# Gated cross-attention with a routed expert layer: a centred gate, a reordered end of the attention, and two evictions and the gates' tanh moved at its start

## The chip, the core and the metric

The kernel runs on one core of one Trainium2 chip. The core has five engines with a queue each: TensorE (PE, with its weight loads shown as PEld), VectorE (DVE), ScalarE (ACT), GpSimd (POOL) and SyncE (SP, which here only issues DMAs). The time is that of the device, in microseconds (us), for one execution; the reported one is the median of several runs.

## What is computed

The reference is one block of a transformer: layer norm without weights, cross-attention with 16 heads of 64 over 128 context rows per batch, a gated residual, a second layer norm, and a routed expert layer (8 experts, the best two of each token, 1024 places per expert), again with a gate.

```python
x = x + jnp.tanh(g_xattn[0]) * _L0_xattn_ref(_layernorm(x), ctx_768, Wq, Wk, Wv, Wo, bo)   # x: 32 x 128 x 256
x = x + jnp.tanh(g_ffn[0]) * _L0_ffn_ref(_layernorm(x), gate_w, fc1_w, fc1_b, fc2_w, fc2_b)
# in the expert layer:
logits = xf @ gate_w.T                      # 4096 x 8
topv, topi = jax.lax.top_k(softmax(logits), 2)
gates = topv / sum(topv)
loc = place of the token among those of its expert (first choices before second ones)
h = relu(de @ fc1_w[e].T + fc1_b); eo = h @ fc2_w[e] + fc2_b     # de: the rows dispatched to expert e
```

## The kernel before, in words

The 4096 tokens go through two phases. **Phase one** (`attention`) takes 8 groups of 4 batches (512 tokens). A group is 8 steps, one per pair of heads, 64 steps in all; `u` counts steps, `g` groups and `j` the step in its group. Every fp32 product is split into a high and a low float32r part, three matmuls for one. A step on PE transposes the probabilities of step u-2, computes queries, the keys of step u+1 and the values of step u+2, the scores of step u, and the values weighed by the probabilities of step u-2. ACT evicts queries, keys and values and makes the exponentials; DVE finds the maxima, scales and evicts the probabilities, and makes the low halves. All orders are written out by hand, with a semaphore for each dependence.

At fixed steps of a group, `MISC` puts work of the group before it in between: at j=2 the output projection (`O0`, `O1`, 96 matmuls) and on DVE the residual `x1` and its statistics, at j=3 on DVE the normalised rows `xn2` (inside `packed`), at j=4 their transposes (`XA`, `XB`), at j=5 the gate's logits (`LG`) and on DVE `route_masks` (top two, masks), at j=6 the running counts (`PR`), at j=7 the places (`route_slots`). POOL then writes the rows to the expert buffer `disp` in HBM by 8 indirect DMAs (`dispatch`). The last group has no next group to hide in: `finish` on each engine does all of that in one line, in two halves of two batches.

At the start, POOL splits the second halves of all weights into high and low parts, one after another (wv, wq, wk, wo), and only then makes the `rstd` that DVE needs to normalise the next group's input (at u=2). The first two value blocks are evicted by DVE (`first_values`), between low halves of the weights; ACT makes the tanh of the two gates before its first query eviction, and DVE multiplies the output bias by it (`bias_o`).

**Phase two** (`experts`) runs 16 half-experts of 512 rows. SP loads the rows of a half from `disp`; PE transposes them, runs the first and the second layer; POOL adds the results into the output by indirect DMAs. `wait_warm` puts idle matmuls on PE in front of the point where the first rows have to arrive. The weights of expert 0 are loaded and split during phase one: their high halves by ACT, the low halves by two DVE subtractions of 128x2048, which signal `s_e0_lo`.

## Time and profile before

| | us |
|---|---|
| median of 3 runs | 1006.28 (1002.22 to 1009.27) |
| the profiled execution | 1000.94 |
| its span, first to last instruction | 999.2 |

| engine | busy us | share of the span |
|---|---|---|
| PE | 948.6 | 95% |
| DVE | 676.1 | 68% |
| ACT | 504.9 | 51% |
| POOL | 279.5 | 28% |

The times further down are counted from the span's start. Phase one ends with the last matmul of the output projection at about 587 us; phase two's first matmul on dispatched rows is a transpose at 619 us. A row of the timeline gives start, duration, engine, line, operation, what is written and read, and in brackets how long the engine had been idle and what ended that. A busy PE is not a PE at its peak: the granted clock (1.00 or 0.50 of 2.4 GHz) says at which level it ran.

### The profile page before, as it was taken

How to read it: one execution, taken by the hardware profiler on the slowest of the kernel's cores; microseconds unless marked ns; L12 is line 12 of the kernel's file. 1: busy time of each engine (PE TensorE's matmuls, PEld its weight loads, DVE VectorE, ACT ScalarE, POOL GpSimd, SP SyncE). 2: the span in 40 equal slices, each digit the busy share in tenths (PEclk: the TensorE clock that was granted, in tenths of full speed). 3: DMA queues.
4: the chain of work that ended last, by engine and by line, in shares of the span. 5: the costliest groups of instructions: out<-in, count | busy, mean ns of one | idle time of the engine just before them, and what ended most of it. 6: DMA issues, size and time to landing. Idle time of an engine off the chain costs nothing.

```text
span 999.2 us, 18904 instructions
## 1 busy us (share of the span) xinstructions
PE 948.6 (95%) x7158; PEld 830.8 (83%) x7158; DVE 676.1 (68%) x1533; ACT 504.9 (51%) x1564; POOL 279.5 (28%) x295
## 2 busy tenths in 40 slices
PE   7799999999999999999999876999999999999996
PEld 5587888888879879878888674999999999999995
DVE  5668677786786886886767842757575665657572
ACT  3567466564673763674656520535354443535352
POOL 5803025024034052141041123132222222232322
PEclk8989999999999999999999987999999999999999
DMA  9096003011020030021011014353443424252531
GB/s 255 20 299 195 22 2 107 23 45 63 23 85 31 15 101 28 2 85 44 1 44 43 23 41 121 88 145 76 114 112 64 127 49 127 49 129 51 142 58 22
DMA packets 63097, 76.60 MB, mean 77 GB/s; under 512 B 6033, under 2 KB 55096, under 8 KB 63008
## 3 DMA queue, kind: packets, MB, share of 16 engines
q1 hardware_dynamic: 50720, 59.18, 19.6%
q0 software_dynamic: 12288, 16.23, 8.7%
q8 instruction: 57, 0.93, 0.4%
q14 instruction: 32, 0.26, 0.1%
HBM read 46.52 MB, written 29.49 MB: 76 GB/s over the span
## 4 chain that ended last, share of the span: by engine, by line
PE 74%; ACT 9%; DVE 8%; POOL 3%; DMA 2%; issue 2%; SPq 1%; POOLq 0%; DVEq 0%
PE down L1157 6%; PE down L1158 6%; PE down L1156 6%; PE up L1142 6%; PE up L1143 6%; PE up L1144 6%; ACT probs_odd L693 4%; PE out_bank L524 4%; PE probT L511 4%; PE score L536 4%; ACT work L693 2%; PE query_bank L457 2%; PE query_bank L455 2%; PE query_bank L456 2%; PE rT L1126 2%
## 5 line engine op out<-in xcount | busy, mean ns | idle before, releaser
L1098 POOL DMA_INDIRECT out_dram<-eo,index x64 | 99.0, 1547 | 281.0 <-ACT eo L1200 250.2
L1192 ACT ACTIVATE hid<-up,b 128x512 f32<-128x512 f32 x128 | 88.3, 690 | 84.1 <-PE up L1144 84.1
L693 ACT ACTIVATE work<-score,negmax 128x128 f32<-128x128 f32 x256 | 91.4, 383 | 38.1 <-DVE negmax L872 38.1
L693 ACT ACTIVATE probs_odd<-score,negmax 128x128 f32<-128x128 f32 x256 | 91.3, 383 | 37.2 <-DVE negmax L872 37.2
L664 ACT ACTIVATE k_sb<-key_bank 128x512 f32<-128x512 f32 x64 | 38.8, 606 | 133.4 <-PE key_bank L480 133.4
L397 POOL DMA_INDIRECT disp<-packed,slots x64 | 66.6, 1041 | 138.1 <-DVE slots L863 103.7
L872 DVE TENSOR_REDUCE negmax<-score 128x4 f32<-128x512 f32 x128 | 82.0, 682 | 15.8 <-PE score L536 14.9
L1200 ACT ACTIVATE eo<-eo_raw,gate 128x256 f32<-128x256 f32 x64 | 30.8, 505 | 121.2 <-DVE eo_raw L1262 121.2
L1253 DVE TENSOR_TENSOR hid_l<-hid,hid_h 128x512 fp32r<-128x512 f32 x128 | 88.6, 692 | 4.4
L880 DVE COPY pT<-probT 128x512 f32<-128x512 f32 x128 | 82.2, 683 | 10.0 <-PE probT L511 9.9
L1262 DVE TENSOR_TENSOR eo_raw<-down,b 128x256 f32<-128x256 f32 x64 | 25.7, 423 | 85.3 <-PE down L1158 85.3
L536 PEld LDWEIGHTS score<-k_sb,q_sb 64*128 64x128 f32 x1024 | 68.0, 192 | 17.2 <-ACT q_sb L664 15.2
L536 PE MATMUL score<-k_sb,q_sb 64*128 64x128 f32 x1024 | 70.7, 278 | 11.9 <-ACT q_sb L664 11.9
L1251 DVE CAST hid_h<-hid 128x512 fp32r<-128x512 f32 x128 | 55.9, 437 | 32.2 <-ACT hid L1192 31.6
L524 PE MATMUL out_bank<-pT,v_sb 128*64 128x128 f32 x1008 | 70.4, 283 | 3.7 <-DVE aT_l L764 1.9
L1156 PE MATMUL down<-w_split,hid_h 128*128 128x256 f32 x256 | 72.1, 282 | 0.0
L1156 PE MATMUL down<-w_h,hid_h 128*128 128x256 f32 x256 | 72.0, 281 | 0.0
L1158 PE MATMUL down<-w_split,hid_l 128*128 128x256 f32 x256 | 71.5, 279 | 0.0
L1157 PE MATMUL down<-w_split,hid_h 128*128 128x256 f32 x256 | 71.5, 279 | 0.0
L1157 PE MATMUL down<-w_l,hid_h 128*128 128x256 f32 x256 | 71.3, 279 | 0.0
L1158 PE MATMUL down<-w_h,hid_l 128*128 128x256 f32 x256 | 71.3, 279 | 0.0
L524 PEld LDWEIGHTS out_bank<-pT,v_sb 128*64 128x64 f32 x1008 | 54.9, 139 | 12.0 <-DVE xT_l L764 3.1
(231 smaller groups left out, 2789.3 us busy)
## 6 DMA issues: line engine op xcount, KB each, us to landing
rows<-disp SPq DMA_DIRECT2D x18, 516.0 KB, 5.3
w_raw<-fc1T_dram SPq DMA_DIRECT2D x9, 1024.0 KB, 8.5
w_raw<-fc_dram SPq DMA_DIRECT2D x9, 1024.0 KB, 11.0
disp<-fixed SPq DMA_DIRECT2D x1, 8256.0 KB, 33.7
rows<-x_dram SPq DMA_DIRECT2D x16, 512.0 KB, 5.0
out_dram<-rows SPq DMA_DIRECT2D x8, 512.0 KB, 2.9
c_raw<-ctxT_dram SPq DMA_DIRECT2D x8, 256.0 KB, 4.5
c_raw<-ctxT_dram SPq DMA_DIRECT2D x16, 128.0 KB, 4.7
```

The lines of the kernel that those rows point to most:

```text
L397: pool.indirect_dma_start(out=disp[:, :], out_offset=bass.IndirectOffsetOnAxis(ap=slots[:, j, b:b + 1], axis=0), in_=packed[:, b, :], in_o ...
L524: last = mm(bank[hh * DH:(hh + 1) * DH, b * P:(b + 1) * P], v_sb[:, j // 4, b, cols], pT[:, hh, b * P:(b + 1) * P], start=True, stop=True)
L536: last = mm(score[hh][:, t], q_sb[r, t], k_sb[u % 2][r, t], start=True, stop=True)
L693: last = nc.scalar.activation(probs[w % 2][:, c, :], score[hh][:, b * P:(b + 1) * P], ACT.Exp, bias=negmax[:, w % 2, c:c + 1], accum_out=s ...
L872: V.tensor_reduce(negmax[:, w % 2, hh * GB:(hh + 1) * GB], score[hh][:, :].rearrange("p (i k) -> p i k", i=GB), axis=AX, op=ALU.max, negat ...
L880: V.tensor_copy(pT[:, hh, :], probT[hh][:, :]).then_inc(pt_done, 1)
L1098: pool.indirect_dma_start(out=out_rows[:, :], out_offset=bass.IndirectOffsetOnAxis(ap=index[half][:, i:i + 1], axis=0), in_=eo[half][:, i, ...
L1156: mm(o, hid_h[:, k, t], w2_h[par][:, k, :], start=(k == 0), stop=False)
L1157: mm(o, hid_h[:, k, t], w2_l[par][:, k, :], start=False, stop=False)
L1158: last = mm(o, hid_l[:, k, t], w2_h[par][:, k, :], start=False, stop=(k == HK - 1))
L1192: nc.scalar.activation(hid[m % 2][:, :], up[m % 2][:, :], ACT.Relu, bias=b1[par][:, m:m + 1]).then_inc(s_hid, 1)
L1253: V.tensor_tensor(hid_l[:, m, :], hid[m % 2][:, :], hid_h[:, m, :].bitcast(f32), ALU.subtract).then_inc(s_hid_split, 1)
```

## The change

- **Centred gate.** A new item `GC` at u=5 sums the gate's columns on PE, and DVE subtracts their mean from `gate_sb`, once. The logits are then taken from `x1` itself, not from `xn2`: the transposes `XA` and `XB` read `x1` and wait for it alone. The logits lack the factor rstd, which changes no order; `gate_logits` multiplies the difference of the top two by it. `xn2` is still made, for the rows that are dispatched.
- **End of phase one.** The projection of the last group is cut into pairs of heads (`project_pairs`) in four banks and put between the last two attention steps. Statistics of the four batches are made at once; `xn2` is made behind the masks; the low halves of expert 0's first weights move from before the residual to behind `first`. 70 idle matmuls stand behind the counts, where there were 40.
- **Start of phase one.** The first two value blocks are evicted by ACT, right behind the high halves of the key weights. The tanh moves behind step 1 on ACT, the bias product into step 4 on DVE.
- **Phase two.** 96 bytes are left free in front of `rows_1`.

```diff
+    if g == 0:
+        return ["GC"] if j == 5 else []
...
-        store(NG - 1, NG + 1)
+        store(NG - 1, NG)
...
+            pool.wait_ge(s_xn2_ready, g)
             pool.wait_ge(s_gexp, g)
...
             elif kind in ("XA", "XB"):
-                pe.wait_ge(s_xn2_ready, g)
+                pe.wait_ge(s_o_done, 2 * g)
...
+                    last = nc.tensor.transpose(bank[:, b * P:(b + 1) * P], x1[:, b, k * P:(k + 1) * P], ident[:, :])
...
+            elif kind == "GC":
+                pe.wait_ge(s_small_in, 64)
+                mm(bank[:, 0:E], ones[:, :], gate_sb[:, 0, :], start=True, stop=False)
+                mm(bank[:, 0:E], ones[:, :], gate_sb[:, 1, :], start=False, stop=True).then_inc(s_gc_ready, 1)
...
+            def project_pairs(pairs, batches):
+
+                for j in pairs:
+                    pe.wait_ge(s_at_split, STEPS - NP + j + 1)
+                    for b in batches:
+                        o, t = last_bank(b)[:, 0:D], slice(b * P, (b + 1) * P)
+                        mm(o, aT_h[:, j, t], wo_h[:, j, :], start=(j == 0), stop=False)
+                        mm(o, aT_h[:, j, t], wo_l[:, j, :], start=False, stop=False)
+                        last = mm(o, aT_l[:, j, t], wo_h[:, j, :], start=False, stop=(j == NP - 1))
+                        if j == NP - 1 and b % 2 == 1:
+                            last.then_inc(s_o_ready, 1)
+
             transpose_probs(STEPS - 2)
+            pe.wait_ge(s_v_done, STEPS)
+            project_pairs((0, 1), (0, 2))
             pe.wait_ge(s_at_split, STEPS - 2)
             weigh_values(STEPS - 2)
+            project_pairs((2, 3, 4), (0, 2))
             transpose_probs(STEPS - 1)
+            pe.wait_ge(s_exp, 16 * NG)
+            project_pairs((0, 1, 2, 3), (1, 3))
             weigh_values(STEPS - 1)
-            project_out(query_bank, NG, 0)
-            project_out(value_bank, NG, 2)
+            project_pairs((5,), (0, 2))
+            project_pairs((4, 5), (1, 3))
+            project_pairs((6, 7), range(GB))
...
-            wait_warm(40)
+            wait_warm(70)
...
-        act.wait_ge(s_small_in, 64)
-        nc.scalar.activation(tanh_g[:, :], tanh_g[:, :], ACT.Tanh).then_inc(s_tanh, 1)
+        for b, bank in enumerate((value_bank, key_bank)):
+            act.wait_ge(s_v_ready, b + 1)
+            high(v_sb[:, 0, b, :], bank[:, :]).then_inc(s_v_done, 1)
...
-        first_values(0, value_bank)
         dve.wait_ge(s_w_hi, 3)
         low_kv(wk_raw[0], wk_l, wk_h, wk_d, wk_e, slice(0, R2))
-        first_values(1, key_bank)
...
-            dve.sem_inc(s_gdiff, 1)
...
+        def gate_logits(g):
+
+            dve.wait_ge(s_rstd2, g)
+            V.tensor_tensor(gdiff[:, :], gdiff[:, :], rstd2[:, :], ALU.mult).then_inc(s_gdiff, 1)
...
+            if u == 4:
+                dve.wait_ge(s_tanh, 1)
+                V.tensor_scalar(bias_o[:, :], bias_o[:, :], tanh_g[:, 0:1], None, ALU.mult).then_inc(s_bias_o, 1)
...
+            for half in range(2):
+                dve.wait_ge(s_o_ready, 2 * NG - 1 + half)
+                for b in (2 * half, 2 * half + 1):
+                    last = V.scalar_tensor_tensor(out=x1[:, b, :], in0=last_bank(b)[:, 0:D], scalar=tanh_g[:, 0:1], in1=xr[:, b, :],
+                                                  op0=ALU.mult, op1=ALU.add)
+                last.then_inc(s_o_done, 1)
+            dve.wait_ge(s_o_done, 2 * NG)
+            whole_stats(row_stats(x1, stats2, range(GB)), stats2, mv2, s_stats2)
```

**PE, around the values of the last attention step** (the rows that write `key_bank` with `pT,v_sb`; `query_bank`, `value_bank`, `score0` and `score1` take the output projection, one batch each or two). Before:

```order
L511 MATMUL probT0<-ident,probs_odd 128x128 x4
L511 MATMUL probT1<-ident,probs_odd 128x128 x4
L524 MATMUL key_bank<-pT,v_sb 64x128 x8
L549 MATMUL query_bank<-w2_split0,aT_h 128x256
L550 MATMUL query_bank<-w2_split1,aT_h 128x256
L551 MATMUL query_bank<-w2_split0,aT_l 128x256
```

After the change, at the same place:

```order
L647 MATMUL score1<-w2_split0,aT_h 128x256
L648 MATMUL score1<-w2_split1,aT_h 128x256
L649 MATMUL score1<-w2_split0,aT_l 128x256
L529 MATMUL key_bank<-pT,v_sb 64x128 x8
L647 MATMUL query_bank<-w2_split0,aT_h 128x256
L648 MATMUL query_bank<-w2_split1,aT_h 128x256
L649 MATMUL query_bank<-w2_split0,aT_l 128x256
```

All 96 projection matmuls stood behind the last values; now 12 stand ahead of the values of step 62, 18 between these and the transposes of step 63, 24 between those and the last values, and 42 behind.

**DVE, between the last group's residual and its counts** (`rows` is `x1`, `packed` is `xn2`). Before:

```order
L898 SCALAR_TENSOR_TENSOR rows<-value_bank,fixed,rows 128x512
L768 BN_STATS stats2<-rows 128x6 x2
L778 BN_AGGR mv2<-stats2 128x2 x2
L783 TENSOR_SCALAR packed<-rows,mv2,rstd2 128x256 x2
L978 COPY logits<-probT0 128x16
L978 COPY logits<-probT1 128x16
L817 MAX top<-logits 128x8 x4
```

After:

```order
L803 BN_STATS stats2<-rows 128x6 x4
L813 BN_AGGR mv2<-stats2 128x2 x4
L1015 COPY logits<-out_bank 128x32
L844 MAX top<-logits 128x8 x4
L846 TENSOR_TENSOR gdiff<-top 128x4
L848 MAX_INDEX topi<-top,logits 128x8 x4
L850 CAST choice<-topi 128x8
L852 TENSOR_TENSOR mask<-iota,choice 128x64
L818 TENSOR_SCALAR packed<-rows,mv2,rstd2 128x256 x4
L1022 COPY ranks<-key_bank 128x128
L860 TENSOR_TENSOR gdiff<-gdiff,rstd2 128x4
```

The normalised rows stood ahead of the logits, and stand now behind the masks and ahead of the counts' eviction.

**DVE, at the end of phase one** (`slots` is what POOL's dispatch waits for; the 128x2048 rows are the low halves of expert 0's weights). Before:

```order
L859 TENSOR_SCALAR late<-loc 128x8
L863 TENSOR_TENSOR slots<-slot,late 128x8
L986 TENSOR_TENSOR first<-rank,running 128x64
L764 TENSOR_TENSOR w2_split1<-w2_raw,w2_split0 128x2048
L1210 UNCONDITIONAL_BRANCH
```

After:

```order
L890 TENSOR_SCALAR late<-loc 128x8
L894 TENSOR_TENSOR slots<-slot,late 128x8
L1026 TENSOR_TENSOR first<-rank,running 128x64
L799 TENSOR_TENSOR w1_split1<-w1_raw,w1_split0 128x2048
L799 TENSOR_TENSOR w2_split1<-w2_raw,w2_split0 128x2048
```

Two long subtractions stand behind the slots where there was one; the other one stood ahead of the residual.

## Rows read from the trace of the kernel before

**Rows 1.** Windows, mid phase one: length, busy us by engine, granted clock, DMA.
```profile
100.00:200.00 100.00, 99.18 (x849) 85.79 (x848) 72.59 (x179) 56.15 (x223) 20.66 (x25) 1.00 0.11 38
```
**Rows 2.** Chain that ended last, in order of time: start, us, what.
```profile
34.06 5.80 POOL w_split L357 x7
...
50.81 2.08 PE score L536 x16
```
**Rows 3.** Timeline of the start: start us, us, engine, line, operation.
```profile
17.66 1.08 DVE L764 TENSOR_TENSOR wk_l<-rows,wk_h 128x512 fp32r<-128x512 f32 x1
18.30 1.60 POOL L357 TENSOR_TENSOR wv_l<-rows,wv_h 128x512 fp32r<-128x512 f32 x1
18.68 1.77 DVE L764 TENSOR_TENSOR wk_e<-rows,wk_d 64x512 fp32r<-64x512 f32 x1
20.37 0.68 DVE L797 COPY v_sb<-key_bank 128x512 f32<-128x512 f32 x1
21.27 0.21 ACT L682 ACTIVATE fixed<-fixed 128x2 f32<-128x2 f32 x1 [4.35 <-DMA gate_sb<-gateT_dram]
27.01 0.75 DVE L768 BATCH_NORM_STATS2 stats<-rows 128x6 f32<-128x256 f32 x2 [5.15 <-DMA rows<-x_dram]
42.72 3.52 DVE L783 TENSOR_SCALAR rows<-rows,mv,rstd 128x256 f32<-128x256 f32 x4 [4.15 <-POOL rstd L329]
```
**Rows 4.** Timeline, DVE at j=5 of group 6.
```profile
483.42 0.17 DVE L819 TENSOR_TENSOR gdiff<-top 128x4 f32<-128x4 f32 x1
```
**Rows 5.** Timeline of PE from the last steps to the projection's end.
```profile
570.72 1.71 PE L524 MATMUL out_bank<-pT,v_sb 128*64 128x128 f32 x16 [1.92 <-DVE aT_l L764]
...
575.20 1.09 PE L524 MATMUL key_bank<-pT,v_sb 128*64 128x128 f32 x16 [0.88 <-DVE pT L880]
...
576.23 0.39 PE L549 MATMUL query_bank<-w_split,aT_h 128*128 128x256 f32 x1
...
587.11 0.28 PE L551 MATMUL value_bank<-w_split,aT_l 128*128 128x256 f32 x1
```
**Rows 6.** Timeline from the projection's end to the slots.
```profile
587.23 0.60 PE L644 MATMUL score<-ident,packed 128*128 128x128 f32 x4
587.43 0.75 DVE L898 SCALAR_TENSOR_TENSOR rows<-value_bank,fixed,rows 128x512 f32<-128x512 f32 x1 [1.41 <-PE value_bank L551]
588.51 1.06 PE L651 MATMUL probT<-gate_sb,work 128*128 128x8 f32 x8 [0.69 <-ACT work L664]
590.61 0.74 DVE L783 TENSOR_SCALAR packed<-rows,mv,rstd 128x256 f32<-128x256 f32 x2 [1.25 <-POOL rstd L329]
595.04 0.17 DVE L978 COPY logits<-probT 128x16 f32<-128x16 f32 x1 [3.61 <-PE probT L651]
596.84 0.22 DVE L826 TENSOR_TENSOR mask<-iota,choice 128x64 f32<-128x64 f32 x1
598.28 0.29 DVE L983 COPY ranks<-out_bank 128x128 f32<-128x128 f32 x1 [1.21 <-PE out_bank L575]
601.13 0.17 DVE L863 TENSOR_TENSOR slots<-slot,late 128x8 uint32<-128x8 f32 x1
```
**Rows 7.** Timeline, POOL's indirect DMAs and DVE's long subtractions beside them.
```profile
578.77 2.29 DVE L764 TENSOR_TENSOR w_split<-w_raw,w_split 128x2048 fp32r<-128x2048 f32 x1 [1.12 <-ACT w_split L664]
579.96 1.96 POOL L397 DMA_INDIRECT disp<-packed,slots  x1 [0.30 <-issue]
601.35 2.29 DVE L764 TENSOR_TENSOR w_split<-w_raw,w_split 128x2048 fp32r<-128x2048 f32 x1
602.16 2.45 POOL L397 DMA_INDIRECT disp<-packed,slots  x1 [10.98 <-DVE slots L863]
604.91 0.97 POOL L397 DMA_INDIRECT disp<-packed,slots  x1 [0.30 <-issue]
```
**Rows 8.** Timeline of PE from the counts to the first dispatched rows.
```profile
598.00 11.09 PE L109 MATMUL key_bank<-wk_h 128*128 128x512 f32 x40
618.98 1.97 PE L1126 MATMUL rT<-ident,rows 128*128 128x128 f32 x8 [9.89 <-DMA rows<-disp]
```

More of the change, by code:

```diff
@@ L428, in finish @@
         def finish():
-            for half in range(2):
-                rstd(mv2, var2, rstd2, s_stats2, NG + half, s_rstd2, slice(2 * half, 2 * half + 2))
+            rstd(mv2, var2, rstd2, s_stats2, NG, s_rstd2)
             dispatch(NG)
@@ L946, in step @@
                 route_masks(g)
+                gate_logits(g)
+            if g == 0 and j == 5:
+                dve.wait_ge(s_gc_ready, 1)
+                for k in range(DK):
+                    last = V.scalar_tensor_tensor(out=gate_sb[:, k, :], in0=query_bank[:, 0:E], scalar=-1.0 / D, in1=gate_sb[:, k, :],
+                                                  op0=ALU.mult, op1=ALU.add)
+                last.then_inc(s_gc_done, 1)
             if has_prev and j == 6:
@@ L987, in finish @@
                             running[:, 0, GB, :].unsqueeze(2).to_broadcast([P, E, EH]), ALU.is_lt).then_inc(s_first_done, 1)
+            dve.wait_ge(s_e0_hi, 1)
+            low(wq_l[:, :, :], w1_raw[:, :, :], wq_h[:, :, :]).then_inc(s_e0_lo, 1)
             dve.wait_ge(s_e0_hi, 2)
@@ L1014, in experts @@
     eo_raw = sb("eo_raw", [P, GB, D])
-    rows = [sb(f"rows_{n}", [P, GB, W]) for n in range(2)]
+    rows = [sb("rows_0", [P, GB, W])]
+    sb("line_up_rows", [P, 96 // 4])
+    rows.append(sb("rows_1", [P, GB, W]))
     b2 = [sb(f"b2_{n}", [P, D]) for n in range(2)]
```

63 lines of the change are left out of this document (28 added, 35 removed).

## The prediction

> **What bounds the kernel now.** I read the windows first. In the middle of phase one PE is busy 99.18 of 100 us at granted clock 1.00 [rows 1]: there it is the bound, and only work taken from PE, or a wait put in its way, counts. So I then looked for the places where PE stands still: the start and the end of phase one.
>
> The start I read in the chain of waits and the timeline. The chain does not run over the value blocks. It runs over POOL's splitting of the second halves of the weights, whose last long piece lasts from 34.06 to 39.86; behind it POOL makes the rstd, DVE, idle for 4.15 us on it, normalises from 42.72, and PE goes on at 50.81 [rows 2, 3]. The first maxima hang on something else again: DVE stands 5.15 us in front of 27.01 until the next x has landed from HBM [rows 3].
>
> The end I read in the timeline, where one thing follows another for 50 us. The projection runs from 576.23 to 587.39 [rows 5]; residual, statistics, rstd, normalising, transposes, gate and masks end at 597.06; the slots at 601.30 [rows 6]; the first indirect DMA ends at 604.61 and the others follow every 1.27 us [rows 7]; rows come back at 618.98 [rows 8]. What that chain loses, the kernel loses.
>
> **The change, part by part.**
>
> *Start.* DVE gives up two evictions of 0.68, ACT takes them in the 4.35 us in which it waits for the gate's DMA [rows 3]. PE's first keys can start some 0.7 to 1 us earlier. But the first maxima still wait for x until 27.01, and the normalising at 42.72 for POOL, whose first piece waits for a DMA that the change does not move; without that cover the gain would be about 1 us. I take nothing. The tanh (0.21) goes into ACT's wait for the first maxima, the bias product into DVE's wait for scores in step 4. Against it, DVE and POOL block each other here. DVE's wk_l ends at 18.74, POOL's wv_l, started at 18.30, takes 1.60, and DVE's wk_e, started at 18.68, takes 1.77 and ends 0.55 after wv_l [rows 3]: they went in turns. Without the eviction in front, wk_l starts about 0.5 earlier and falls into POOL's chain. Loss 0 to 0.6; I take 0.3.
>
> *Steady groups.* GC adds two matmuls with 8 columns (a quarter of the gate's product of one group; the eight rows of half such a product take 1.06 [rows 6], so half of that): 0.5 on a busy PE, nothing if PE waits there. DVE's two small operations lie in its wait for scores. The gate's difference gets one more operation per group, of the size of one that takes 0.17 [rows 4], in front of the next maxima, and loses a semaphore step there: 0 to 0.2 for each of 7 groups, bounds 0 and 1.4; adjacent small operations overlap, so I take 0.35 in all. The rstd that it waits for was already waited for two steps earlier.
>
> *Projection.* A matmul takes (587.11 - 576.23) / 95 = 0.1145 [rows 5]. PE falls idle at 570.72 - 1.92 = 568.80. From there: 12 projections (1.37) to 570.17; the values of step 62 still wait until 570.72, and take 1.09 instead of 1.71, as at full clock [rows 5], to 571.81; 18 projections (2.06) to 573.87; the 8 transposes, twice 0.6 less overlap [rows 6], 1.1 to 574.97; 24 projections (2.75) to 577.72, which hide the eviction before the last values; these 1.09 to 578.81; 42 projections (4.81) to 583.62. The end was 587.39: 3.8 saved. What filled 1.92 + 0.88 of idleness and two stretches at half clock is now work.
>
> *Residual to slots.* Half 0 of x1 is ready in time; the two operations for half 1 (0.75 together [rows 6]) end at about 584.5. From transposes to the end of the gate's product an undisturbed half takes 588.51 + 1.06 - 587.23 = 2.34 [rows 6]; with 0.1 for the queue behind half 0 the logits are at 587.0. Statistics and rstd, about 3 us, run beside that. From logits to masks 597.06 - 595.04 = 2.02 [rows 6]: 589.0. Now xn2 stands in front of the counts: four batches, 2 x 0.74 = 1.48 [rows 6], 590.5; PE's counts are hidden under it. From there to the slots' end 601.30 - 598.28 = 3.02 [rows 6], plus 0.15 for the multiplied difference: 593.67. It was 601.30: 7.6 saved. If rstd were late, the normalising would wait for it; it has over a microsecond to spare.
>
> *Dispatch.* Here some comes back. An indirect DMA takes 0.97, but the two that met a 128x2048 subtraction of DVE took 1.96 and 2.45, and ended 0.86 and 0.97 after the subtraction's end [rows 7]. So POOL's first step is held until DVE lets go. Before, one such subtraction lay there (601.35 to 603.64); now two follow the slots: 593.7 to 596.0 and to 598.3. If POOL gets no turn between them, its first DMA ends at 598.3 + 0.9 = 599.2 against 604.61: 5.4 saved. If it gets its turn, as wv_l did between wk_l and wk_e [rows 3], one DMA passes and the second ends between 599.2 and 600.1 against 604.91 + 0.97 = 605.88: 5.8 to 6.7. I take 6.3, since that row is the nearest. Then POOL's queue, the rows and everything behind come 6.3 earlier. The weights' low halves are done at about 599, over 10 us before they are needed; SP, which waits for them before it loads expert 1, does not notice.
>
> The Trainium skill ("SBUF — State Buffer", section "Who interferes with whom") states both that whoever of DVE and GpSimd comes first keeps the shared port for its whole instruction, and, marked as inferred, that a tensor_tensor does not hold up the writing of DMA descriptors, since it takes only the read interface. Rows 7 disagree with the second as far as these indirect DMAs go. By it the stall would be gone, which is rival A.
>
> *Idle matmuls.* At full clock one takes 0.23, twice the 0.1145 of half as many columns; 40 took 11.09 [rows 8], so about 8 ran at half clock, at 0.46. 30 more make 18.0, from about 590 to 608; rows arrive at about 612.7, so they cost nothing. PE then idles some 5 us instead of 9.89, and I expect its transposes at half clock as before (1.97 [rows 8]). At full clock it would save up to 1.3; one more stretch at half clock could cost up to 1.7. I take 0. The 96 bytes in front of rows_1 touch the second half's rows, for which PE does not wait.
>
> *Sum.* -6.3 + 0.3 + 0.5 + 0.35 = -5.15. Against the profiled execution, 1000.94 (span 999.2 and 1.7 around it), that is 995.8. The median of the three runs stands 0.53% above that execution, so 1006.28 x 995.8 / 1000.94 = 1001.1.
>
> **The rivals.**
>
> *A, no stall at the dispatch.* POOL reads its slots before DVE's next subtraction locks it out, or is not locked out at all. The first DMA starts 0.86 after the slots (as 602.16 did) and ends at 595.5, 9.1 earlier than 604.61. For it: POOL has to read its slots only at a DMA's start, so one that began a moment ahead of a subtraction could run on. Against it: both DMAs that began inside a subtraction waited [rows 7], and DVE starts its subtraction 0.8 ahead of POOL. Net -9.1 + 1.15 = -8, time 998.2.
>
> *B, the start gains too.* The earlier first keys would have to reach step 3. That needs POOL's chain to end earlier, since DVE waits 4.15 for it [rows 3]; it could if POOL and DVE met more kindly. About 1 us for and 0.3 no longer against: time 999.8. Little speaks for it.
>
> *C, the projection saves nothing.* PE's gaps of 1.92 and 0.88 [rows 5] do not close, because a pair of heads waits for DVE's low half, or open again elsewhere, and the clock falls as before. For it: `project_pairs` waits for each low half, and PE serves its queue in order. Against it: pair 7, the last to wait, starts more than 3 us behind the last values. Then 6.3 - 3.8 = 2.5 is left, less 1.15: time 1004.9.
>
> *D, slower.* The 70 idle matmuls stand in PE's queue ahead of the first dispatched rows. At half clock throughout they take 70 x 0.46 = 32 and end at about 622, 3 later than the 618.98 of before: with the costs above, +4 and 1010.4. It decides against the change as soon as about 50 of the 70 run at half clock; before, only about 8 of 40 did [rows 8]. Unlikely.
>
> **How the numbers follow.** My sum 0.60, A 0.15, B 0.08, C 0.13, D 0.04. The likeliest is 1001.1. All of it within bounds: the fast end is A with the clock kept, -9.1 - 1.3 + 0.7 = -9.7, or 996.5; the slow end of my sum is -5.4 + 0.6 + 0.5 + 1.4 + 1.7 = -1.2, or 1005.1, which takes in C. I add a microsecond on either side for the spread of a median whose single runs lay 7 us apart: 995.5 to 1006.
>
> One per cent, 10 us, is about what a measurement of this kernel can tell from no change. Faster than that, below 996.2, needs A together with B or a kept clock: 0.08. Slower, above 1016, needs D and something that I do not see: 0.03. Within 1%: 0.89.
>
> **What would show it right or wrong.** Right, if in the profile after: the last values' matmul on key_bank stands inside the projection and this ends near 583.6; the slots end near 593.7 (both plus what the start and the groups add, about 1); an indirect DMA stands longer than 0.97 beside the two subtractions, and rows arrive near 613; PE resumes at about 51 at the start, as before. Wrong, if all eight indirect DMAs take 0.97 (A), if PE resumes a microsecond earlier at the start (B), if idle time stands between the projection's parts or at the gate's products (C), or if the idle matmuls end after the rows' landing (D). A loss of more than 2 us between 60 and 565 would show that I priced the gate's new steps too low.

## The result, and the profile after

| | before | after |
|---|---|---|
| median, us | 1006.28 (1002.22 to 1009.27) | 998.35 (996.78 to 1000.18) |
| ratio | | 0.9921, 95% interval 0.9900 to 0.9942 |
| the profiled execution | 1000.94 | 997.99 |
| its span | 999.2 | 996.3 |

The change saves 0.8%, 7.9 us. That lies inside the range given (995.5 to 1006) and 2.75 below its point. Two later comparisons of the same two kernels, on two chips, gave 0.9914 (0.9887 to 0.9941; 1006.47 to 998.93) and 0.995 (0.9933 to 0.9968; 1001.68 to 996.66): 7.5 and 5.0 us.

The windows show the middle of phase one as it was [rows 1], PE at 98.58 of 100 us (columns as there: length, then busy us of PE, PEld, DVE, ACT, POOL, granted clock, DMA share, GB/s):

```profile
100.00:200.00 100.00, 98.58 (x847) 85.04 (x846) 72.67 (x179) 55.78 (x221) 21.44 (x25) 1.00 0.12 38
```

The timeline of the start (start us, us, engine, line, operation, in brackets the idle time and what ended it):

```profile
15.27 1.65 POOL L327 TENSOR_SCALAR wv_h<-rows 128x512 fp32r<-128x512 f32 x1 [3.35 <-DMA rows<-wv_dram]
...
16.54 0.60 ACT L691 ACTIVATE v_sb<-value_bank 128x512 f32<-128x512 f32 x1 [0.33 <-PE value_bank L504]
...
18.01 1.58 POOL L362 TENSOR_TENSOR wv_l<-rows,wv_h 128x512 fp32r<-128x512 f32 x1
...
24.91 0.75 DVE L803 BATCH_NORM_STATS2 stats<-rows 128x6 f32<-128x256 f32 x2 [6.45 <-DMA rows<-x_dram]
...
41.86 3.49 DVE L818 TENSOR_SCALAR rows<-rows,mv,rstd 128x256 f32<-128x256 f32 x4 [4.86 <-POOL rstd L334]
...
49.91 2.08 PE L541 MATMUL score<-k_sb,q_sb 64*128 64x128 f32 x16 [6.81 <-ACT q_sb L691]
```

ACT now evicts the values (16.54). DVE still stands in front of the next x (now 6.45 us, to 24.91) and in front of POOL's rstd (4.86 us, to 41.86), as in [rows 3]. PE goes on at 49.91 instead of 50.81 [rows 2], but POOL's first split also began earlier, at 15.27, when its weights had landed. From that split to PE's scores it is 49.91 - 15.27 = 34.64.

The timeline of the end, PE and DVE together, answers [rows 5] and [rows 6]:

```profile
567.81 1.16 PE L541 MATMUL score<-k_sb,q_sb 64*128 64x128 f32 x16 [1.32 <-ACT q_sb L691]
...
572.93 1.09 PE L529 MATMUL out_bank<-pT,v_sb 128*64 128x128 f32 x16 [0.50 <-DVE aT_l L799]
...
579.84 1.09 PE L529 MATMUL key_bank<-pT,v_sb 128*64 128x128 f32 x16
...
585.50 0.48 DVE L1009 SCALAR_TENSOR_TENSOR rows<-query_bank,fixed,rows 128x256 f32<-128x256 f32 x1 [3.04 <-PE score L649]
...
585.79 0.28 PE L649 MATMUL score<-w_split,aT_l 128*128 128x256 f32 x1
...
587.78 1.95 PE L678 MATMUL out_bank<-gate_sb,work 128*128 128x8 f32 x16
...
589.77 0.19 DVE L1015 COPY logits<-out_bank 128x32 f32<-128x32 f32 x1 [0.64 <-PE out_bank L678]
...
591.47 0.23 DVE L852 TENSOR_TENSOR mask<-iota,choice 128x64 f32<-128x64 f32 x1
591.62 1.38 DVE L818 TENSOR_SCALAR packed<-rows,mv,rstd 128x256 f32<-128x256 f32 x4
...
595.83 0.17 DVE L894 TENSOR_TENSOR slots<-slot,late 128x8 uint32<-128x8 f32 x1
```

The last values (579.84) have no idle time in front, and the gap of 1.92 is 0.50. The slots end at 596.00, not 601.30, though the scores of step 63 start 2.21 later than before (567.81 against 565.60): 7.5 gained between the two.

Behind the slots, POOL's indirect DMAs and DVE's subtractions, and PE to the first dispatched rows, for [rows 7] and [rows 8]:

```profile
592.63 18.41 PE L111 MATMUL probT<-wk_h 128*128 128x512 f32 x70
...
596.05 4.49 DVE L799 TENSOR_TENSOR w_split<-w_raw,w_split 128x2048 fp32r<-128x2048 f32 x2
...
596.95 2.37 POOL L403 DMA_INDIRECT disp<-packed,slots  x1 [5.66 <-DVE slots L894]
599.62 1.76 POOL L403 DMA_INDIRECT disp<-packed,slots  x1 [0.30 <-issue]
601.68 0.98 POOL L403 DMA_INDIRECT disp<-packed,slots  x1 [0.30 <-issue]
...
614.44 1.89 PE L1170 MATMUL rT<-ident,rows 128*128 128x128 f32 x8 [3.40 <-DMA rows<-disp]
```

Two DMAs stand at 2.37 and 1.76, the others at 0.98. The idle matmuls end at 611.04, 3.40 before the rows.

### The profile page after: what moved, and what is told of

Its sections match the earlier page's. It is cut to its first block, busy times and chain, and to the rows that moved or that the text cites. A ratio compares the mean times of both kernels' runs of the same rounds, so it can differ in the third digit from the quotient of the medians.

```text
span 996.3 us, 18970 instructions
## 1 busy us (share of the span) xinstructions
PE 954.7 (96%) x7192; PEld 833.6 (84%) x7192; DVE 676.6 (68%) x1542; ACT 506.1 (51%) x1566; POOL 282.0 (28%) x293
## 4 chain that ended last, share of the span: by engine, by line
PE 79%; ACT 7%; DVE 6%; POOL 3%; DMA 2%; issue 2%; SPq 1%; POOLq 0%; DVEq 0%; another core or an unknown queue 0%
PE down L1202 6%; PE down L1201 6%; PE down L1200 6%; PE up L1186 6%; PE up L1187 6%; PE up L1188 6%; PE score L541 5%; PE out_bank L529 5%; PE probT L516 5%; ACT probs_odd L726 3%; ACT work L726 2%; PE query_bank L462 2%; PE query_bank L460 2%; PE query_bank L461 2%; PE key_bank L485 2%; PE rT L1170 2%
## 5 line engine op out<-in xcount | busy, mean ns | idle before, releaser
L541 PEld LDWEIGHTS score<-k_sb,q_sb 64*128 64x128 f32 x1024 | 66.8, 189 | 18.4 <-ACT q_sb L691 14.8
L541 PE MATMUL score<-k_sb,q_sb 64*128 64x128 f32 x1024 | 70.3, 277 | 12.1 <-ACT q_sb L691 11.1
```

The source lines that it names most:

```text
L541: last = mm(score[hh][:, t], q_sb[r, t], k_sb[u % 2][r, t], start=True, stop=True)
```

## Where the time lies, trace by trace

Most of what follows was read from one table, worked out from the traces. Its stretches are: from ACT's eviction of the query of step 8 to the start of the scores of step 63 (the middle); from those scores to the start of the last projection matmul, to the end of the slots, and to the first transposes of dispatched rows (`rT`); and from these to PE's end (phase two).

| kernel | step 8 at | middle | last projection | slots | rT | phase two |
|---|---|---|---|---|---|---|
| before | 85.45 | 480.15 | 21.51 | 35.70 | 53.38 | 370.58 |
| before_again | 85.43 | 484.94 | 21.07 | 35.34 | 53.06 | 371.91 |
| start_only | 84.76 | 479.80 | 21.67 | 35.91 | 53.60 | 370.07 |
| after | 84.94 | 482.87 | 17.98 | 28.19 | 46.63 | 372.02 |
| after_again | 86.09 | 480.86 | 17.99 | 28.19 | 46.83 | 371.68 |
| after_third | 85.21 | 479.46 | 17.98 | 28.18 | 46.58 | 371.87 |
| start_undone | 84.89 | 485.89 | 18.16 | 28.37 | 46.88 | 371.75 |
| proj_undone | 85.53 | 480.66 | 21.52 | 31.43 | 49.92 | 371.74 |
| low_late | 84.65 | 485.62 | 17.95 | 28.18 | 44.69 | 370.89 |
| low_both | 85.24 | 481.64 | 17.96 | 28.59 | 45.11 | 371.93 |
| no_dispatch | 85.56 | 479.71 | 17.95 | 28.18 | 46.64 | 371.99 |
| no_pad | 86.29 | 480.51 | 17.96 | 28.19 | 46.64 | 370.14 |
| shift | 84.61 | 478.77 | 17.99 | 28.20 | 46.70 | 371.99 |
| best | 84.02 | 481.11 | 17.91 | 28.68 | 45.06 | 369.17 |

The end repeats to some tenths from trace to trace; the middle does not.

## The experiments

### The two kernels a second time

No edit. The question was the middle: the scores of step 63 stood 2.2 later in the trace of after, with DVE waits that the trace of before does not have.

> The kernel before, unchanged, for a second trace. Theory: the first trace of before (1000.94, while the timed runs had a median of 1006.28) was a lucky execution, and the one-microsecond waits of DVE ahead of its maxima, which the trace of after shows once in each of groups 2 to 6, belong to this program whatever the change. Then this trace has such waits too, and the scores of step 63 come 1 to 3 us later than 565.60. Rival: those waits came with the change. Then this trace has none, and scores(63) stand at 565.6 within 0.5. By either, from scores(63) to the first up matmul of phase two it is 57.2 within 0.7.

> The changed kernel, unchanged, for a second trace. Theory: the waits of about 1 us ahead of maxima move or change in number from execution to execution (0 to 3 us in all over the groups), and the end, from scores(63) to the first up matmul, is 50.6 within 0.7, 6.6 less than before. Rival: the waits belong to the change; then they stand at the same steps again with the same 1 us, and sum to the same 2 to 3 us. Time 0.99 to 0.994 of before.

Measured: before 1006.78 in that execution, after 998.93 of median. In the trace of before_again the waits are there (timeline, first step of group 3):

```profile
228.83 1.01 POOL L397 DMA_INDIRECT disp<-packed,slots  x1 [0.30 <-issue]
...
230.65 1.29 DVE L872 TENSOR_REDUCE negmax<-score 128x4 f32<-128x512 f32 x2 [1.01 <-PE score L536]
```

So they belong to the program, not to the change. The first trace of before was an execution that escaped them, and its 1000.94 was below every timed run beside it. The second took 5.84 more, of which 484.94 - 480.15 = 4.8 lie in the middle. The scores of step 63 came 4.8 later than 565.60, more than the 1 to 3 expected. For after the waits stood mostly at the same steps again (first step of groups 3 to 7, 1.1 each), as the rival had it, and not at moving ones, as the theory did; yet the middle was 2.0 shorter. The end came as expected in both: from the scores of step 63 to the first `up` matmul 57.39 in before_again and 50.43 in after_again.

### The dispatch taken out of the middle

```diff
+            if g < NG:
+                return
             for j in range(2):
-                if j == 1 and g < NG:
-                    pool.wait_ge(s_disp, 16 * GB * (2 * g - 1))
                 for b in range(GB):
...
-            else:
-                pool.wait_ge(s_disp, 16 * 2 * GB * g)
+            elif g == NG:
+                pool.wait_ge(s_disp, 16 * 2 * GB)
```

This kernel leaves out 56 of the 64 indirect DMAs of phase one, so only its trace is used.

> The changed kernel without the indirect DMAs of its first seven dispatches (56 of the 64; their rows stay blank, so phase two works on blank rows; the eight DMAs of the last group stay). It is for its trace alone. So far five of six traces show DVE waiting about 1 us ahead of its maxima in the first step of groups 3 to 6 or 7, and that step takes 6.7 to 6.9 instead of 5.85. Theory: those waits are the other side of what holds the indirect DMAs at the end: POOL writes descriptors and DVE does not get its turn. Then all waits above 0.35 us are gone here, the first two steps of a group take 5.85 and 6.6 each time, and a group of the middle 69.6. Rival: the waits come from something else in those steps (the next x and its statistics, the fetching of code). Then the first step still takes 6.7 to 6.9.

Timeline of the first step of group 3 in after, then in no_dispatch:

```profile
226.82 1.16 PE L541 MATMUL score<-k_sb,q_sb 64*128 64x128 f32 x16 [0.44 <-issue]
...
227.13 0.75 DVE L803 BATCH_NORM_STATS2 stats<-rows 128x6 f32<-128x256 f32 x2
...
227.16 0.98 POOL L403 DMA_INDIRECT disp<-packed,slots  x1 [0.30 <-issue]
...
228.90 1.29 DVE L903 TENSOR_REDUCE negmax<-score 128x4 f32<-128x512 f32 x2 [1.02 <-PE score L541]
```

```profile
226.10 1.16 PE L541 MATMUL score<-k_sb,q_sb 64*128 64x128 f32 x16 [0.42 <-ACT q_sb L691]
...
227.30 1.29 DVE L903 TENSOR_REDUCE negmax<-score 128x4 f32<-128x512 f32 x2
```

With the dispatch the maxima start 2.08 after the scores' start, without it 1.20. In the first two steps of groups 2 to 7 the maxima start 1.09 to 1.47 after the scores' start in no_dispatch, and up to 2.19 after it in after. In no_dispatch the first two steps of groups 2 to 5 take 5.85 and 6.6, and these groups 69.5 each; in after the same groups take 69.3 to 70.3. So the cause of the waits is shown: POOL's indirect DMAs. What in them stops DVE is not; the wait ends 0.76 after the DMA's row. What the waits cost is less than their sum: groups 2 to 5 of after take 69.9 on the mean, 0.4 more than without the dispatch, because the long third step takes 17.8 to 18.2 there instead of 18.5. And the middle of no_dispatch (479.71) is not shorter than that of after_third (479.46), which has the waits.

### The start undone, and the start alone

start_undone, as a difference from after; start_only makes the reverse of it in before:

```diff
-        for b, bank in enumerate((value_bank, key_bank)):
-            act.wait_ge(s_v_ready, b + 1)
-            high(v_sb[:, 0, b, :], bank[:, :]).then_inc(s_v_done, 1)
...
+        act.wait_ge(s_small_in, 64)
+        nc.scalar.activation(tanh_g[:, :], tanh_g[:, :], ACT.Tanh).then_inc(s_tanh, 1)
...
+        first_values(0, value_bank)
...
+        first_values(1, key_bank)
+        dve.wait_ge(s_tanh, 1)
+        V.tensor_scalar(bias_o[:, :], bias_o[:, :], tanh_g[:, 0:1], None, ALU.mult).then_inc(s_bias_o, 1)
...
```

> The changed kernel with its start as before: the first two value blocks evicted by DVE, the gates' tanh ahead of the first query, the bias product ahead of the first step. Theory: the start gives nothing, since the normalising waits for POOL and the first maxima for x; PE resumes at the same time after the start of POOL's first split (within 0.5), and the time is that of the changed kernel within 1 us (0.992 to 0.994 of before). Rival B: the start gives about 1 us; then PE resumes 0.8 to 1.2 later, and this kernel stands at 0.993 to 0.995, 1 us above the changed one.

> The kernel before with nothing changed but its start (first two value blocks by ACT, tanh behind step 1, bias product in step 4). Undoing this part of the changed kernel cost 2.4 us of median (1001.35 against 998.93), though in the traces PE resumed at the same time. Theory of the prediction: nothing at the start, so 0.999 to 1.001 of before, and the 2.4 were spread. Rival B: the start gives 1 to 2.5 us: 0.9975 to 0.999, and in the trace either PE resumes behind the normalising 0.8 earlier or the first group ends 1 to 2 us earlier (step 8's query at 84 instead of 85.4).

start_undone stood at 1001.35 (0.9944 of before, 0.9919 to 0.9968), 2.4 above the changed kernel beside it; the two intervals against before overlap. start_only stood at 1002.09 against 1001.81: 1.0002 (0.9986 to 1.0019). In the traces, from POOL's first split to PE's scores behind the normalising it is 34.31, 34.66 and 34.78 with the old start (before, before_again, start_undone), and 33.59 (start_only), 34.64 (after), 34.38 (after_again), 34.90 (after_third) with the new one. Step 8 comes at 84 to 86 with either. So the start gives nothing where it was made. The profiled run of start_undone lies 5.0 above that of after_again in the middle (485.89 against 480.86), but low_late, with the new start, has 485.62 there. Both lost time in group 1, ahead of the first indirect DMA (153.57 in after). In step 8 DVE's statistics wait for the next x to land (timeline of DVE in low_late, then in low_both, where nothing waits):

```profile
90.14 0.75 DVE L803 BATCH_NORM_STATS2 stats<-rows 128x6 f32<-128x256 f32 x2 [4.06 <-DMA rows<-x_dram]
```

```profile
86.67 0.76 DVE L803 BATCH_NORM_STATS2 stats<-rows 128x6 f32<-128x256 f32 x2
```

Group 1 takes 74.33 in low_late, 72.70 in start_undone, where the wait is 3.91, and 70.33 in low_both. Expert 0's first weights, in flight at the same time, landed 35.9 after their issue in low_late and 32.8 in low_both. In the three traces with the old start the wait is 2.78 to 3.91 and group 1 takes 72.2 on the mean; in the eleven with the new start the wait is 0 to 4.06 and group 1 takes 70.8. That hints at a gain of 1.4 in group 1 through the landing of x, a way that neither the prediction nor rival B had. It is not shown: the traces are single executions, and start_only gained nothing in its timed runs.

### The projection in one piece again

```diff
-            pe.wait_ge(s_v_done, STEPS)
-            project_pairs((0, 1), (0, 2))
             pe.wait_ge(s_at_split, STEPS - 2)
             weigh_values(STEPS - 2)
-            project_pairs((2, 3, 4), (0, 2))
             transpose_probs(STEPS - 1)
+            weigh_values(STEPS - 1)
+            pe.wait_ge(s_v_done, STEPS)
             pe.wait_ge(s_exp, 16 * NG)
-            project_pairs((0, 1, 2, 3), (1, 3))
-            weigh_values(STEPS - 1)
-            project_pairs((5,), (0, 2))
-            project_pairs((4, 5), (1, 3))
-            project_pairs((6, 7), range(GB))
+            project_pairs(range(NP), (0, 1))
+            project_pairs(range(NP), (2, 3))
```

> The changed kernel with its last projection whole and behind the last two attention steps, as before, in the four banks and with all the rest of the new end. Theory: PE's two gaps and its half clock come back, and the projection ends 3.8 later after scores(63); so does all behind it: from the query of step 63 to the first transposes of dispatched rows 51.1 instead of 47.4, time 3.8 above the changed kernel (0.995 to 0.996 of before). Rival C: interleaving saves nothing, because something else (DVE's low halves) sets the end; then 47.4 stays.

Timeline of PE in proj_undone:

```profile
566.20 1.16 PE L541 MATMUL score<-k_sb,q_sb 64*128 64x128 f32 x16 [1.32 <-ACT q_sb L687]
...
571.32 1.09 PE L529 MATMUL out_bank<-pT,v_sb 128*64 128x128 f32 x16 [1.91 <-DVE aT_l L795]
...
575.80 1.09 PE L529 MATMUL key_bank<-pT,v_sb 128*64 128x128 f32 x16 [2.20 <-DVE pT L907]
...
587.72 0.28 PE L649 MATMUL score<-w_split,aT_l 128*128 128x256 f32 x1
```

Both gaps are back, 1.91 and 2.20 against 0.50 and none. The projection ends 21.52 - 17.98 = 3.5 later, the first transposes 49.92 - 46.68 = 3.2 later. So the interleaving is worth 3.5 at the projection's end and 3.2 at the transposes, and rival C is refuted. Here the gap in front of the last values is 2.20 at granted clock 1.00, where before had 0.88 [rows 5], with the values of step 62 slowed to 1.71: the same loss in another shape. The time was 1000.87, 0.9996 of before (0.9982 to 1.0010), 6.75 above low_both on the same chip; the traces give 49.92 - 45.11 = 4.8 of that at the end. Expected was 0.995 to 0.996, so the time was missed. By the terms found below some 2 us of the change should be left in this kernel, which is at the edge of its interval. The changed kernel itself was not timed on that chip, so where these are lost stays open.

### The long subtractions behind the dispatch

```diff
+            dve.wait_ge(s_disp_done, NG + 1)
             dve.wait_ge(s_e0_hi, 1)
             low(wq_l[:, :, :], w1_raw[:, :, :], wq_h[:, :, :]).then_inc(s_e0_lo, 1)
```

That is low_late. In low_both the last two of these lines stand ahead of `residual_start(NG)`, and the new wait stands ahead of the second subtraction.

> The changed kernel with both 128x2048 subtractions of DVE put behind the eight indirect DMAs of the last dispatch (DVE waits for their landing first). Theory: the first two of these DMAs stood at 2.37 and 1.76 only because a subtraction held the port; now all eight take 0.97, the second ends about 2.2 earlier after the slots, and rows, first up matmul and end come 2.2 earlier: 0.990 of before; the weights' low halves end near 611, still ahead of the first up matmul. Rival: the first DMAs are slow for another reason (POOL's queue, their own descriptors); then they stay above 1.5, and the time does not move. Second rival: the low halves are now what phase two waits for; then the first up matmul waits for DVE.

> The changed kernel with the first 128x2048 subtraction of expert 0 back ahead of the last residual, in DVE's idle time there (3.04 us in front of the residual), and the second behind the dispatch. Theory: the eight indirect DMAs take 0.97 each as with both behind it, and the first subtraction (2.25) is hidden: the same 2 us gained as with both late (0.988 to 0.989 of before), and the low halves are done some 2 us earlier, which nobody waits for. Rival: the early subtraction pushes the residual or holds up POOL's sums of x and bias; then the residual starts later than 18.4 after the query of step 63, and up to 2 us of the gain are lost.

Timeline of low_late from the slots to the first rows:

```profile
598.29 0.17 DVE L894 TENSOR_TENSOR slots<-slot,late 128x8 uint32<-128x8 f32 x1
...
599.41 1.11 POOL L403 DMA_INDIRECT disp<-packed,slots  x1 [5.67 <-DVE slots L894]
600.82 0.97 POOL L403 DMA_INDIRECT disp<-packed,slots  x1 [0.30 <-issue]
...
610.95 4.49 DVE L799 TENSOR_TENSOR w_split<-w_raw,w_split 128x2048 fp32r<-128x2048 f32 x2 [12.36 <-POOLq L414]
...
614.96 1.10 PE L1171 MATMUL rT<-ident,rows 128*128 128x128 f32 x8 [1.30 <-DMA rows<-disp]
```

The first DMA takes 1.11 instead of 2.37, the second 0.97 instead of 1.76, and the first transposes come 46.68 - 44.69 = 2.0 earlier. This shows that the subtractions held the DMAs. The weights' low halves end at 610.95 + 4.49 = 615.44, not near 611 as expected, but the first `up` matmul (617.63) does not wait for them: the second rival is out. In low_both the same is gained less 0.4, since the early subtraction runs into the residual (timeline of DVE):

```profile
582.78 2.29 DVE L799 TENSOR_TENSOR w_split<-w_raw,w_split 128x2048 fp32r<-128x2048 f32 x1 [1.11 <-issue]
584.99 0.48 DVE L1011 SCALAR_TENSOR_TENSOR rows<-query_bank,fixed,rows 128x256 f32<-128x256 f32 x1
```

The residual starts 584.99 - 566.87 = 18.12 after the scores of step 63, where after has 585.50 - 567.81 = 17.69; from the query of that step (566.17) it is 18.82, beyond the 18.4 that the rival had named, so that it has some of its due. Medians: low_late 996.89 (0.9884, 0.9851 to 0.9917) beside 998.93 of the changed kernel, low_both 994.12 (0.9923, 0.9906 to 0.9940) on another chip, where before had 1001.81. low_both was expected at 0.988 to 0.989, which lies outside its interval; against the changed kernel it was not timed.

### The 96 bytes, the dispatch shifted, and all together

no_pad:

```diff
-    rows = [sb("rows_0", [P, GB, W])]
-    sb("line_up_rows", [P, 96 // 4])
-    rows.append(sb("rows_1", [P, GB, W]))
+    rows = [sb(f"rows_{n}", [P, GB, W]) for n in range(2)]
```

shift, where the dispatch behind the places stays for the last two only; best is no_pad, shift and low_both in one:

```diff
                 rstd(mv1, var1, rstd1, s_stats1, g + 2, s_rstd1)
+            if g > 1:
+                if g == NG - 1:
+                    pool.wait_ge(s_negmax, 2 * (NP * g + 2))
+                dispatch(g - 1)
+                dispatched(g - 1)
...
```

> The changed kernel once more, as the measure for the three kernels beside it on the same chip. Theory: 0.990 to 0.995 of before, from the query of step 63 to the first transposes of dispatched rows 47.4, waits of about 1 us of DVE ahead of the maxima in the first step of groups 3 to 6. Rival to the account of the end: that stretch comes out more than 0.7 away from 47.4.

> The changed kernel without the 96 free bytes ahead of rows_1. In every trace with them a half-expert of phase two takes 22.68 once in four and 23.09 otherwise, and the last piece 12.34; in the three traces of before's phase two it is 22.68 every second time, and 11.93: from the first transposes to PE's end 370.1 to 371.9 without them, 370.9 to 372.0 with. The prediction took nothing for them. Theory: the bytes make the difference; then every second one takes 22.68 here and the last piece 11.93, 1.5 to 2 us less in all. Rival: it comes from the other end of phase one or from the code's place; then the pattern of once in four stays.

> The changed kernel with the dispatch of each steady group moved on POOL from behind the places to behind the next group's rstd1, so that its eight indirect DMAs fall into the long step with the output projection (18.5 us) and not beside the first two maxima of a group. Theory: the waits of DVE ahead of those maxima are gone as without any dispatch, the first two steps take 5.85 and 6.6, and from step 8's query to that of step 63 it is 479 to 479.5 instead of 480 to 485: 1 to 4 us less time, 0.988 to 0.992 of before. Rival: DVE or PE now waits in the third or fourth step of the group (for rstd2 behind the dispatch, or for its turn), and the time is the changed kernel's or more.

> All that has paid or may pay together: the changed kernel, the first 128x2048 subtraction ahead of the last residual and the second behind the dispatch, the steady dispatches moved as in the run with the shift, and no free bytes ahead of rows_1. Theory: the gains lie in different places and add: 2 us at the last dispatch, 1 to 4 in the middle, 0 to 1.5 in phase two: 0.984 to 0.988 of before. Rival: the shift costs as much as it gives, and it stands at 0.988 to 0.990, as with the subtractions alone.

Measured on one chip, before at 1001.68: after_third 996.66 (0.9950, 0.9933 to 0.9968), no_pad 994.63 (0.9923, 0.9905 to 0.9941), shift 995.10 (0.9938, 0.9922 to 0.9953), best 992.45 (0.9910, 0.9893 to 0.9926). The median of no_pad lies 2.0 below that of the changed kernel, as expected, with intervals that overlap a little. shift (0.988 to 0.992 expected) and best (0.984 to 0.988, its rival 0.988 to 0.990) both came out slower than expected.

*no_pad.* The first transposes of four half-experts one after another in after, then of three in no_pad (timeline of PE):

```profile
721.30 1.03 PE L1170 MATMUL rT<-ident,rows 128*128 128x128 f32 x8
...
743.99 1.03 PE L1170 MATMUL rT<-ident,rows 128*128 128x128 f32 x8
...
767.08 1.03 PE L1170 MATMUL rT<-ident,rows 128*128 128x128 f32 x8
...
790.18 1.03 PE L1170 MATMUL rT<-ident,rows 128*128 128x128 f32 x8
```

```profile
719.68 1.03 PE L1168 MATMUL rT<-ident,rows 128*128 128x128 f32 x8
...
742.77 1.03 PE L1168 MATMUL rT<-ident,rows 128*128 128x128 f32 x8
...
765.45 1.03 PE L1168 MATMUL rT<-ident,rows 128*128 128x128 f32 x8
```

A half-expert takes 22.69, 23.09, 23.10 in after (one in four is short), 23.09, 22.68 in no_pad (every second one, as in before). The 0.41 lies in the second layer: the 96 `down` matmuls there, 95 steps from start to start, take 11.27 in a long half and 10.87 in a short one, 0.1186 and 0.1144 a step. The groups of instructions of the tile `down` that read the second weight buffer `w_h` (min/median/max in ns), after and after_third:

```profile
L1200 PE MATMUL down<-w_h,hid_h x256: 281/281/364, 675.9 to 986.0; 128*128 128x256 f32 x128
```

```profile
L1200 PE MATMUL down<-w_h,hid_h x256: 276/281/367, 673.0 to 982.6; 128*128 128x256 f32 x128
```

In after none of these takes less than 281; in after_third, the same kernel, the shortest takes 276, and there it is those of `w_split` that take no less than 281. So which half is the short one changes from execution to execution. How often there is one does not: in all nine traces with the bytes one in four is short, in no_pad and best every second one. Without the bytes phase two is 371.87 - 370.14 = 1.7 shorter. Counted behind the first piece, which varies from 13.7 to 16.1, phase two takes 357.1 in every trace with the bytes, 355.4 in no_pad, best and start_only, and 355.9 in before and before_again, where one short half fewer stands. So the bytes cost 1.3 to 1.7; by what mechanism, these runs don't tell.

*shift.* In the first two steps of groups 2 to 7 the maxima start 1.09 to 1.46 after the scores' start, as without the dispatch (timeline of the first step of group 3, and the first shifted DMA):

```profile
226.91 1.29 DVE L908 TENSOR_REDUCE negmax<-score 128x4 f32<-128x512 f32 x2
...
236.38 1.11 POOL L403 DMA_INDIRECT disp<-packed,slots  x1 [0.99 <-POOL packed L327]
```

The middle is the shortest of all, 478.77, and the median 1.6 below the changed kernel beside it, with overlapping intervals: likely a gain, not a sure one. In part the DMAs only moved their cost: the third step of group 2 takes 19.37 in shift, 18.52 in before. *best* is 4.2 below the changed kernel, the intervals apart. Its middle (481.11) is not short, though its maxima do not wait for the dispatch either: the fourth step of group 7 took 8.03 where shift had 6.67. DVE normalises the rows there (timeline of best):

```profile
534.70 3.15 DVE L823 TENSOR_SCALAR packed<-rows,mv,rstd 128x256 f32<-128x256 f32 x4
```

POOL's sums of x and bias run from 534.76 to 537.70 beside it, as soon as x has landed. In shift, where they start 0.88 into it, the four operations take 1.79, and in proj_undone, where they start 0.3 before its end, 1.38. So POOL's sums seem to lengthen the middle too; no run takes them away. The parts that best adds at the end and in phase two show as expected (rT at 45.06, phase two 369.17).

## Why the prediction was right, and where its terms were not

**Start: +0.3 foretold, nothing found where it was made.** The cover was named rightly (x at the first maxima, POOL at the normalising). The collision that I feared is there, since POOL's wv_h and wv_l took 1.65 and 1.58 (1.13 and 1.60 before), but over the traces the way from POOL's first split to PE shows no loss. Rival B has start_only against it; the 1.4 less in group 1 are a hint that no timed run bears out.

**Steady groups: +0.85 foretold, about 0 found.** The step with GC takes 6.94 instead of 6.59: +0.35, foretold 0.5. The step with the multiplied difference takes 8.87 on the mean of groups 2 to 6, 8.91 before: 7 x -0.04 = -0.3, foretold +0.35. The term was mis-sized. That the semaphore step which it loses weighs as much as the operation which it gains is my reading; no run takes the two apart. The sign that I had set for a price too low here, a loss of more than 2 us between 60 and 565, appeared (2.2 at the scores of step 63), and meant something else: the waits beside the dispatch and a longer fourth step in group 7 (7.51 against 6.69), both of which before_again has too.

**Projection: -3.8 foretold, -3.5 found** (21.51 - 17.98; 3.5 with the projection undone). Step by step, counted from the scores of step 63: the values of step 62 were to start at 5.12 and did (572.93 - 567.81), the last values at 12.1 (12.03), the last 42 matmuls at 13.2 (13.05). These took (585.79 - 580.86) / 41 = 0.120 each, not 0.1145; that is most of the difference. Their new order over four banks is not the cause: in low_late the same 42 in the same order took (588.23 - 583.47) / 41 = 0.116 (timeline of PE, the first and the last of them):

```profile
583.47 0.38 PE L647 MATMUL query_bank<-w_split,aT_h 128*128 128x256 f32 x1
...
588.23 0.28 PE L649 MATMUL score<-w_split,aT_l 128*128 128x256 f32 x1
```

There the 18 and the 24 ahead of the last values ran slower instead, and the projection ended at 17.95 all the same. What sets the rate stays open.

**Residual to slots: -3.8 foretold, -4.0 found.** From the last projection matmul to the slots' end it was 35.70 - 21.51 = 14.19 and is 28.19 - 17.98 = 10.21; together -7.5, foretold -7.6. With the projection whole (proj_undone) this stretch is 31.43 - 21.52 = 9.91, so the gain does not hang on the interleaving. What of it comes from the transposes that wait for x1 alone, from the statistics made at once and from xn2 behind the masks, no run takes apart. The step was right with a wrong detail: half 0 of x1 is not ready early, since pairs 6 and 7 run over all four batches; all four residuals stand at 585.50 and later. The gate's product took 1.95 for both halves, and statistics and rstd were covered.

**Dispatch: +1.3 given back foretold, 0.8 found** (from the slots to rT 18.4 to 18.6 in the three traces of after, 17.7 in those of before). POOL got its turn between the two subtractions, as I chose: one DMA at 2.37, the second at 1.76. Rival A needed 0.97 for all; low_late shows what makes the difference. The Trainium skill ("SBUF — State Buffer", section "Who interferes with whom") holds, marked as inferred, that a tensor_tensor leaves the writing of DMA descriptors alone. These runs disagree: 2.37 and 1.76 beside two tensor_tensor, 1.11 and 0.97 without. Whether a DMA is held in writing its descriptors or in reading its slots, they don't tell.

**Idle matmuls: 0 foretold, 0 found.** They end at 611.04, and rT runs at 1.89 as before at half clock. Rival D did not come near. The prediction gave no row for the 1.3 that a kept clock would save; low_late, which kept it, shows 3.94 - 2.67 = 1.27 from rT to the first `up` matmul.

**The 96 bytes: 0 foretold, +1.3 to +1.7 found.** This step failed. I put it at nothing because PE does not wait for the rows behind the bytes. The cost lies elsewhere: in the second layer's matmuls, which read `hid_h`, `hid_l` and the second weights, all allotted ahead of the bytes in the kernel's text. They read nothing that stands behind the bytes in that order.

**The sum.** -6.7 (scores of step 63 to rT, 46.68 on the mean of three traces against 53.35) + 0.35 - 0.3 + 1.7 = -4.95 (-5.35 with 1.3 for the bytes), against -5.15 foretold. That this fits is luck in part: the cost of the bytes, which was left out, is made up for by terms that came out lower than foretold, the end by 0.4, the gate by 0.65, the start by 0.3 and GC by 0.15. On the chip of the last runs the medians lie 5.0 apart, as that. In the two other comparisons they lie 7.9 and 7.5 apart, and 2.5 to 3 us of this no term holds; the 1.4 that the traces hint at in group 1 would be half of it. The traces place the spread of single executions in the middle (478.8 to 485.9, in kernels of either kind): in group 1, where DVE waits for x (69.9 to 74.3), in the steps where DVE and POOL's DMAs meet, and in the fourth step of group 7. Why before lost more in two comparisons stays open. My scaling by 1006.28 / 1000.94 took for granted that both kernels stand equally far above a lucky execution. The profiled execution of after, foretold at 995.8, stood at 997.99, and the median only 0.04% above it instead of 0.53%. So the 2.75 by which 998.35 lies below 1001.1 are what is left of an error of +2.2 and one of the scaling, of -4.9.

## What to carry to other kernels

Ahead of costing a change against one profiled execution, look how that execution stands in the timed runs, and in which stretch the others are longer. Long two-input operations of DVE belong behind a burst of indirect DMAs that something waits for, not in front of it (2.0 at the first transposes here). To move such a burst into a step where no short DVE operation decides for PE took the waits away, and gained 1.6 in the median, with overlapping intervals. Free bytes between buffers can cost time in matmuls that do not read what stands behind them, so a change of placement is worth a look at the rate of all matmuls.

## What the hardware did that was not expected

- An indirect DMA of POOL can also hold up DVE, not only DVE the DMA: maxima that follow the scores 1.20 after their start without a dispatch start 2.08 after it beside one (228.90 in after), and the first step of a group grows from 5.85 to 6.7 to 6.9. The same phase can go either way: in the first trace of before the scores were done 0.91 after the DMA's start and the maxima did not wait, in before_again 0.92 after it and they waited 0.9. The Trainium skill ("SBUF — State Buffer", section "Who interferes with whom") states that a tensor_reduce never contends on this chip; the late operation here is one, though no run shows that it is itself what is held.
- The matmuls of phase two's second layer run at two rates, 0.1144 and 0.1186 from start to start at granted clock 1.00, and 96 bytes of placement decide how often each is had. The last 42 of the projection show two rates as well, 0.120 in after and 0.116 in low_late.
- The first transposes ran at half clock in most traces and at full clock in two, those where PE stood still least ahead of them. The windows 614 to 618 of after and of low_late (the third number from the end is the granted clock; 1.00 is 2.4 GHz):

```profile
614.00:618.00 4.00, 3.56 (x13) 3.18 (x14) 1.39 (x2) 1.19 (x2) 0.00 (x0) 0.57 0.81 200
```

```profile
614.00:618.00 4.00, 2.85 (x16) 2.20 (x17) 3.12 (x7) 1.09 (x2) 0.00 (x0) 1.00 0.87 252
```

  After 3.40 of idleness they took 1.89, with a clock that is mostly at 1.2 GHz there; after 1.30 in low_late they took 1.10, at full clock, and after 0.91 in best 1.09. The length of the idle time does not settle it alone: they took 1.97 after 2.53 in low_both, at half clock throughout, and 1.49 after 3.20 in shift, at a mean of 0.68. From rT to the first `up` matmul that is 617.63 - 614.96 = 2.67 in low_late against 618.38 - 614.44 = 3.94.
